# Moving the transposing DMAs of the probabilities from SyncE's queue to ScalarE's, and the context loads the other way

## The edit

The transposes are issued by ScalarE, in the step two after the one that made the probabilities (TURN_LAG = 2), between the eviction of the projection and that of p. Loads of context chunks 3 to 48 are issued by SyncE, as soon as the chunk before in the same buffer has been split.

```diff
+TURN_LAG = 2
...
-            def turn_p(c, u):
-
-                if after(c, -1):
-                    sp.wait_ge(pv_done, NB * (c - 1) + u + 1)
-                    sp.sem_inc(may_turn, 1)
-                sp.wait_ge(p_low, NB * c + u + 1)
-                sp.sem_inc(may_turn, 1)
-                sp.dma_start_transpose(pt_s[:, u, :, :, :].rearrange("p k b q -> p (k b) q"),
-                                       p_s[:, u % 4, :, :].rearrange("p k c -> p (k c)")).then_inc(turned_p[u], 16)
-
             def step(c, odd):
-                for u in range(NB):
-                    if exists(c, 0):
-                        turn_p(c, u)
+                if exists(c, 4):
+
+                    sp.wait_ge(ctx_high, DT * (c + 3))
+                    sp.wait_ge(ctx_low, DT * (c + 3))
+                    load_chunk(c + 4, odd)
...
                     if exists(pc, 0):
                         proj_highs(pc, pg, odd if u == 0 else 1 - odd)
+                    tc, tu = back(c, u, TURN_LAG)
+                    if exists(tc, 0):
+
+                        act.wait_ge(p_low, NB * tc + tu + 1)
+                        if after(tc, -1):
+                            act.wait_ge(pv_done, NB * (tc - 1) + tu + 1)
+
+                        act.sem_inc(may_turn, 1)
+                        act.dma_start_transpose(pt_s[:, tu, :, :, :].rearrange("p k b q -> p (k b) q"),
+                                                p_s[:, tu % 4, :, :].rearrange("p k c -> p (k c)")).then_inc(turned_p[tu], 16)
                     tc, tu = back(c, u, 1)
...
-                    if u == 1 and exists(c, 3) and after(c, 0):
-                        act.wait_ge(ctx_low, DT * (c + 2))
-                        act.sem_inc(may_load, 1)
-                        k = c + 3
-                        src = ctxt[k] if isinstance(k, int) else ctxt[bass.ds(k, 1)].rearrange("a p t c -> p (a t) c")
-                        act.dma_start(ctx_f[1 - odd][:, :, :], src).then_inc(ctx_loaded[1 - odd], 16)
```

More of the change, by code:

```diff
@@ L152, in layer @@
         wg_high, wg_low = sem("wg_high"), sem("wg_low")
-        may_turn, may_load = sem("may_turn"), sem("may_load")
+        may_turn = sem("may_turn")
         wk_loaded, wv_loaded = sem("wk_loaded"), sem("wv_loaded")
```

## What the kernel has to compute

```python
def _L0_xattn_ref(Q, K, V, Wq, bq, Wk, bk, Wv, bv):
    H, DK, D_MODEL = 16, 64, 512
    q, k, v = proj(Q, Wq, bq), proj(K, Wk, bk), proj(V, Wv, bv)
    scores = jnp.einsum('bhqd,bhkd->bhqk', q, k) / jnp.sqrt(jnp.float32(DK))
    attn = jax.nn.softmax(scores, axis=-1)
    out = jnp.einsum('bhqk,bhkd->bhqd', attn, v)
    return out.transpose(0, 2, 1, 3).reshape(B, -1, D_MODEL)
...
x = x + _L0_xattn_ref(_layernorm(x, axis=-1), ctx_1024, ctx_1024, ...)   # x 1x256x512, ctx 1x25088x512
x = x + _L0_attn_ref(_layernorm(x, axis=-1), ...)                        # self attention, 256 tokens
x = x + _L0_ffn_ref(_layernorm(x, axis=-1), ...)                         # 8 experts, top 2
```

## Baseline

| what | value |
| --- | --- |
| time, median of 3 runs (lowest to highest) | 1716.2 us (1715.44 to 1716.28) |
| the profiled execution: its time, its span | 1716.2 us, 1714.4 us |
| busy TensorE / VectorE / ScalarE / GpSimd | 97% / 86% / 75% / 24% |
| chain that ended last: TensorE / VectorE / ScalarE / DMA | 95% / 2% / 1% / 1% |
| transposing DMAs | 392, issued from SyncE's queue |
| loads of context chunks of 1024 KB | 3 from SyncE's queue, 46 from ScalarE's |

### Its profile

One profiled execution on the slowest core, in us unless ns is written; L12 is line 12 of the kernel. 1 busy time (PEld: TensorE's weight loads), 2 busy tenths in 40 slices (PEclk: granted clock), 3 DMA queues, 4 the chain that ended last, 5 costly groups with the idle time before them and its releaser, 6 DMA issues.

```text
span 1714.4 us, 39196 instructions
## 1 busy us (share of the span) xinstructions
PE 1663.8 (97%) x13412; PEld 1000.5 (58%) x13412; DVE 1478.3 (86%) x2349; ACT 1282.9 (75%) x3167; POOL 407.2 (24%) x500
## 2 busy tenths in 40 slices
PE   6999999999999999999999999999999687999998
PEld 3555555555555555555555555555555465777776
DVE  6999999999999999999999999999999846776765
ACT  4788888888888888888888888888888634655554
POOL 3232233232232232332232332332332100000000
PEclk9999999999999999999999999999999875999999
DMA  6446455554545545555554555545554670465551
GB/s 240 99 106 129 104 122 110 119 126 104 128 104 122 127 104 124 106 125 116 112 127 104 124 106 121 128 104 125 108 124 81 110 241 1 149 219 187 210 192 50
DMA packets 442397, 215.93 MB, mean 126 GB/s; under 512 B 416736, under 2 KB 422880, under 8 KB 435568
## 3 DMA queue, kind: packets, MB, share of 16 engines
q1 hardware_dynamic: 435440, 166.83, 43.0%
q10 hardware_dynamic: 6912, 48.51, 8.2%
HBM read 111.96 MB, written 0.56 MB: 66 GB/s over the span
## 4 chain that ended last, share of the span: by engine, by line
PE 95%; DVE 2%; ACT 1%; DMA 1%; issue 1%; POOL 0%; SPq 0%; DVEq 0%; ACTq 0%; POOLq 0%
PE ps_proj L865 59%; PE ps_s L830 10%; PE ps_proj L947 9%; PE ps_o L846 8%; PE ps_o L970 4%; PE ps_s L903 1%; PE ps_proj L883 1%; PE ps_proj L914 1%; DVE wsp L662 1%; DMA ctx_f<-ctxt_dram 1%; PE ps_o L890 0%; PE ps_o L814 0%; POOL ctx_s L300 0%; PE ps_proj L924 0%; PE ps_s L794 0%
## 5 line engine op out<-in xcount | busy, mean ns | idle before, releaser
L865 PE MATMUL ps_proj<-ctx_s,wk_s 128*128 128x512 f16 x2352 | 541.3, 380 | 8.9 <-POOL ctx_s L300 8.8
L865 PE MATMUL ps_proj<-wv_s,ctx_s 128*128 128x512 f16 x2352 | 539.3, 379 | 0.0
L300 POOL TENSOR_TENSOR ctx_s<-ctx_f,ctx_s 128x512 f16<-128x512 f32 x196 | 272.9, 1393 | 894.5 <-ACT ctx_s L350 894.5
L389 ACT ACTIVATE prob<-ps_s,nmax 128x256 f32<-128x256 f32 x784 | 364.1, 469 | 112.0 <-DVE nmax L588 103.1
L865 PEld LDWEIGHTS ps_proj<-ctx_s,wk_s 128*128 128x128 f16 x2352 | 217.5, 98 | 243.7 <-POOL ctx_s L300 9.2
L865 PEld LDWEIGHTS ps_proj<-wv_s,ctx_s 128*128 128x128 f16 x2352 | 217.1, 98 | 232.2
L581 DVE TENSOR_REDUCE cmax<-ps_s 128x2 f32<-128x512 f32 x392 | 269.3, 687 | 62.5 <-PE ps_s L830 55.6
L598 DVE SCALAR_TENSOR_TENSOR k_s<-ps_proj,bk_s,k_s 64x512 f16<-64x512 f32 x392 | 294.1, 750 | 12.1 <-ACT k_s L358 2.9
L607 DVE SCALAR_TENSOR_TENSOR p_s<-prob,p_s 128x512 f16<-128x512 f32 x392 | 268.7, 685 | 7.7 <-ACT p_s L382 1.6
L382 ACT ACTIVATE p_s<-prob 128x512 f16<-128x512 f32 x392 | 246.9, 630 | 4.8
L830 PE MATMUL ps_s<-k_s,q_s 128*128 128x256 f16 x1568 | 236.9, 274 | 4.5 <-ACT prob L389 4.2
(11 more groups left out here) (119 smaller groups left out, 1154.3 us busy)
## 6 DMA issues: line engine op xcount, KB each, us to landing
wst<-w_dram SPq DMA_DIRECT2D x96, 512.0 KB, 4.3
ctx_f<-ctxt_dram ACTq DMA_DIRECT2D x46, 1024.0 KB, 5.0
pt_s<-p_s SPq DMA_TRANSPOSE x392, 3.1
ctx_f<-ctxt_dram SPq DMA_DIRECT2D x3, 1024.0 KB, 9.5
w_in_sb<-w_in_dram SPq DMA_DIRECT2D x1, 3072.0 KB, 11.7
tisa<-tisa_scores SPq DMA_DIRECT2D x3, 1024.0 KB, 14.6
w_f<-wk_dram SPq DMA_DIRECT2D x1, 1024.0 KB, 7.5
w_f<-wv_dram SPq DMA_DIRECT2D x1, 1024.0 KB, 11.5
```

The source lines that it names most:

```text
L300: pool.tensor_tensor(out=ctx_s[odd][1][:, t, :], in0=ctx_f[odd][:, t, :], in1=ctx_s[odd][0][:, t, :], op=ALU.subtract).then_inc(ctx_low, 1)
L389: ins = act.activation(prob[:, u % 4, r * HC:(r + 1) * HC], ps_s[:, u % 2, r * HC:(r + 1) * HC], ACT.Exp, bias=nmax[odd][:, col:col + 1], ...
L865: ins = pe.matmul(ps_proj[:, u % 4, :], lhsT, rhs, start=(t == 0 and n == 0), stop=(t == DT - 1 and n == 2))
```

## Timing with the edit

The kernel now needs 0.51% more time.

The changed kernel takes 1725.0 us (median of four; 1724.0 to 1725.9) against 1716.2 us: 8.8 us more, ratio 1.0051 with a 95% interval of 1.0037 to 1.0065. The profiled executions have spans of 1714.4 and 1722.4 us.

The account below looks back on a forecast made before the run. TensorE was taken to bound the loop, ScalarE with VectorE the last chunk. Adding 6 us for slower last-chunk rounds and 1 us for its later start to 1716.2 gave 1723 us, range 1716 to 1785.

Parts of the forecast that it names:

- The loop stays at TensorE's pace: Chunk loop: TensorE, busy 500.00 of 500 us, keeps setting the pace, 3.38 us per head pair, despite the added issues.
- add 250 us: Chunk loop: if ScalarE stood still during issues, 392 head pairs would take about 0.64 us longer each; not expected.
- the evictions cover most of an issue: Chunk loop, ScalarE: K and V evictions directly ahead of the transpose can cover most of its 1.232 us issue.
- The long side of the forecast: Chunk loop: 0.15 us of each of 392 head pairs not hidden, VectorE's low part late; 59 us more, 1782.
- The ring of 2.8 us in the last chunk: Last chunk: transpose waits for p's low part and holds back the next high part; about 2.8 us, before 1.9.
- The forecast's way to no slowdown: Last chunk: ScalarE arrives ahead, p evictions not held, earlier chunk loads shorten the start; 1716 us; same given 0.14.
- The sum: 7 us forecast: Whole kernel: 6 us from the last chunk's rounds plus 1 us for its later start, added to 1716.2 us.
- seven times 0.9 us: Last chunk: seven head pairs each 0.9 us longer, counted as 6 us.
- The later start of the chunk: Last chunk: its stretch, from 1346.83 us on before, begins later, put at 1 us.
- Leaves at once as before: End of last chunk: the last transpose is issued at once, as in the kernel before; no time added.

## Review

### Why the forecast was right, and which terms were off

**Main cause.** Nearly all of the loss is made in the last of the 49 chunks into which the context rows are cut, by eight of 392 transposes. There TensorE has no projection of a next chunk to do. The transpose of one p (the probabilities of one head pair, of which a chunk has eight) sits in ScalarE's stream ahead of the eviction of the next p, and waits for its own low part. That closes a ring over two engines: low part of p on VectorE (0.69 us), issue of its transpose (1.25 us), high part of the next p (0.63 us), its low part, with 0.25 us between. A head pair took 2.82 us instead of 1.9. With just these eight given back to SyncE the changed kernel took 1717.9 us, 1.0 us more than the kernel before timed beside it (1716.9 us) instead of 8.8; with just these eight moved to ScalarE in the kernel before, that took 1723.2 us, 6.3 us more. Both edits name the same cause from either side.

**The loop stays at TensorE's pace: right.** It was forecast that issues would overlap work already handed on, not add 250 us. TensorE stayed busy for 500.00 of 500 us. The forecast had the evictions cover most of an issue; that was too kind. They cover 0.64 of 1.25 us; 0.61 us is exposed before each eviction of p (53.9 us in 89 head pairs). It costs nothing because ScalarE had 0.59 us idle in each head pair. In a stretch of 300 us it had waited 43.5 us for two of VectorE's results (23.7 and 19.8 us), and the idle time before the same two groups of instructions went from 25.8 and 19.8 us to 1.1 and 0. The long side of the forecast, 0.15 us of each head pair that isn't hidden, didn't come. But the room is used up: in that stretch nothing but the issues leaves ScalarE idle for long.

**The ring of 2.8 us in the last chunk: right in kind and size.** Forecast 1.23 + 0.63 + 0.69 + 0.25 = 2.8 us, measured 2.82. The rival, that ScalarE's own stream of issue, eviction and exponentials takes 2.8 us whatever the low part does, fits the chain of waits of the changed kernel as well, since the exponentials end at nearly the same moment as the low part. It fell when the last chunk's issues were put one step later, which lets the ring span two head pairs: the spacing went to 2.16 us and the time to 1721.6 us. The forecast's way to no slowdown, that ScalarE comes into the last chunk ahead and the evictions of p aren't held, failed on both counts: the first exponentials there came 2.1 us late, and an issue stood ahead of every eviction.

**The sum: 7 us forecast, 8.8 measured.** For the last chunk seven times 0.9 us was counted and rounded down to 6; it took 22.2 instead of 15.1 us, 7.1 more, six rounds of 0.96 us and a full issue of 1.25 us ahead of the last eviction of p. The later start of the chunk was put at 1 us and is 1348.89 - 1346.83 = 2.1 us: TensorE's first scores of the chunk come 1.2 us later (kernel before and then changed kernel), and ScalarE is held for the rest, since an issue and an eviction that belong to the chunk before stand ahead of the exponentials.

```profile
1345.28 0.60 PE L830 MATMUL ps_s<-k_s,q_s 128*128 128x256 f16 x4
```

```profile
1346.46 0.60 PE L827 MATMUL ps_s<-k_s,q_s 128*128 128x256 f16 x4
```

From the two together, 9.2 us at the last eviction of p, 1.2 us are given back behind it, since the spans of the profiled executions differ by 8.0 us. No such gain was forecast: each of the two terms was 1.1 us too small, and it is luck that this made up for one of them. Most of the gain can be seen in the chain of waits: its first run of 64 projection matmuls, kernel before and changed kernel.

```profile
1375.77 16.50 PE ps_proj L883 x64
```

```profile
1385.04 15.63 PE ps_proj L880 x64
```

These matmuls took 0.87 us less. The granted clock in the 16 us windows around these is 0.85 before (1376 to 1392) and 0.90 after (1385 to 1401).

**"Leaves at once as before": right.** The last low part ended at 1372.48 and its transpose was issued at 1372.69; before, at 1363.30 and 1363.39.

**What stays open.** TensorE is 1.2 us late at 200 us in the changed kernel. Part of that is there before the first transpose (0.33 us at 50 us). The rest comes at three chunk boundaries: the scores around them are 3.82, 3.49 and 3.69 us apart instead of 3.38. At the first of them a projection waits 0.27 us for the split of the context; that ScalarE's issues hold that split up was not shown. With the loads back on ScalarE TensorE was still 0.9 us late, so most of it isn't the loads. Its part in the time is near what one run differs from another: with the last chunk's eight transposes back on SyncE the scores still come late, and the time was 1717.9 us, ratio 1.0007 with an interval of 0.9998 to 1.0017.

### What to carry to other kernels

A steady loop that is bound by one engine can take in a lot on another engine's stream, as far as work already handed on covers it or that engine's idle time takes it in; the last iterations, where the bounding engine runs out of work, may not, so cost an added issue there first. Count not only an engine's idle time but the rings: an in-order stream that holds a wait on another engine ahead of work this engine needs next makes one, and where the ring is longer than any engine's busy time, its length is the pace. A longer lag widens such a ring (2.16 us a head pair here for 2.82), and putting only the last iterations' issues back on an idle queue took it away (1.92 us).

### What the runs showed of the hardware

ScalarE's stream runs ahead of its arithmetic, but only a little. In the changed kernel's timeline an issue begins while three instructions that precede it in program order haven't started:

```profile
701.92 1.25 ACTq L377 DMA_TRANSPOSE pt_s<-p_s  x1
...
702.10 0.20 ACT L362 ACTIVATE alpha<-dmax 128x8 f32<-128x8 f32 x1
702.20 0.67 ACT L350 ACTIVATE k_s<-ps_proj,bk_s 64x512 f16<-64x512 f32 x1
...
702.89 0.68 ACT L351 ACTIVATE k_s<-ps_proj,bk_s 64x512 f16<-64x512 f32 x1
```

What stands behind the issue waits for it to end: in the last chunk an issue runs from 1355.57 to 1356.82 us, and the eviction of p behind it starts at 1356.91.

A tiny operation of VectorE took six times as long beside GpSimd. Timeline of the kernel before: a minimum of two values per partition (128x2) beside GpSimd, and the same operation without GpSimd at work:

```profile
701.60 1.04 POOL L315 TENSOR_TENSOR o_acc<-o_acc,alpha 128x512 f32<-128x512 f32 x1
701.70 0.96 DVE L588 SCALAR_TENSOR_TENSOR nmax<-cmax,nmax 128x2 f32<-128x2 f32 x1
...
706.28 0.16 DVE L588 SCALAR_TENSOR_TENSOR nmax<-cmax,nmax 128x2 f32<-128x2 f32 x1
```

The 0.96 us one ends at 702.66, just after GpSimd's at 702.64. The Trainium skill, SBUF — State Buffer, "SBUF: two separate sides", describes an exclusive lock on a port pair that VectorE's operations with two inputs in SBUF share with GpSimd; the trace agrees. In the changed kernel fewer of them collide: this operation averages 0.32 us from 700 to 1000 us instead of 0.47, the difference of two maxima (dmax) 0.16 us instead of 0.64, and VectorE is busy 438 instead of 464 of 500 us, a gain that the loop, bound by TensorE, doesn't turn into time.
